# Up products of the experts from three float32r products, and maxima products in pairs

## The diff under test

From block 11 on each float32 up product is made of three float32r products: high part of the weights by high part of the block, high by low, and low by high. ScalarE makes the high parts of the weights of the next block, one quarter behind each silu, and of the block, behind the affine step; GpSimd subtracts to get the low parts of the weights; VectorE subtracts to get those of the block. The maxima products beside the blocks start at block 14, two in one go behind the gate half of units 0 and 2, in banks 7 and 0. The number of maxima products made beside the blocks stays 84. GpSimd loads the second pair of heads from block 18 on, between its subtractions.

```diff
-EARLY = 26
-EARLY_ROW = MAXMM + 8
+SPLIT_FROM = 11
+EARLY, EARLY_STEP = 14, 2
+EARLY_ROW = MAXMM // 2 + 4
...
+        def low_part(t, p, u):
+            pool.wait_ge(s_uh, UNITS * (t - SPLIT_FROM) + u + 1)
+            cols = slice(2 * u * P, 2 * (u + 1) * P)
+            nc.gpsimd.tensor_tensor(up_low[p][:, :, cols], w_up[p][:, :, cols], up_high[:, p, :, cols].bitcast(F32),
+                                    ALU.subtract).then_inc(s_ul, 1)
...
+            if isinstance(t, int) and t >= SPLIT_FROM:
+                act.wait_ge(s_hT, t + 1)
+                nc.scalar.copy(h_parts[:, p, 0], hT[p]).then_inc(s_hh, 1)
+
+        def high_part(t, p, u):
+            act.wait_ge(s_wu[p], 32 * (t // 2 + 1))
+            cols = slice(2 * u * P, 2 * (u + 1) * P)
+            nc.scalar.copy(up_high[:, p, :, cols], w_up[p][:, :, cols]).then_inc(s_uh, 1)
...
                 nc.scalar.activation(sil[u % 2], x2c[u % 2], ACT.Silu).then_inc(s_sl, 1)
+                if isinstance(t, int) and ahead and t + 1 >= SPLIT_FROM:
+                    high_part(t + 1, 1 - p, u)
...
                 max_product(n, 0, e, bank[7])
+                max_product(n, 0, e + 1, bank[0])
...
+            split = isinstance(t, int) and t >= SPLIT_FROM
+            if split:
+                pe.wait_ge(s_hl, t - SPLIT_FROM + 1)
...
+                    if split and j:
+                        pe.wait_ge(s_ul, UNITS * (t - SPLIT_FROM) + u + 1)
                     for i in range(2):
                         h0 = (2 * u + i) * P
-                        for c in range(DC):
+                        for m in range(3 * DC if split else 0):
+                            c = m // 3
+                            w = (up_high[:, p], up_high[:, p], up_low[p])[m % 3]
+                            ins = mm(bk[:, i * BLK:(i + 1) * BLK], w[:, j * DC + c, h0:h0 + P],
+                                     h_parts[:, p, int(m % 3 == 1), c, :], start=(m == 0), stop=(m == 3 * DC - 1))
+                        for c in range(0 if split else DC):
                             ins = mm(bk[:, i * BLK:(i + 1) * BLK], w_up[p][:, j * DC + c, h0:h0 + P], hT[p][:, c, :],
                                      start=(c == 0), stop=(c == DC - 1))
                     ins.then_inc(done, 1)
-                    if isinstance(t, int):
-                        beside(t, 2 * u + 1 - j)
+                    if isinstance(t, int) and j:
+                        beside(t, u)
...
+            if isinstance(t, int) and ahead and t + 1 >= SPLIT_FROM:
+                dve.wait_ge(s_hh, t + 2 - SPLIT_FROM)
+                V.tensor_tensor(h_parts[:, 1 - p, 1], hT[1 - p], h_parts[:, 1 - p, 0].bitcast(F32),
+                                ALU.subtract).then_inc(s_hl, 1)
```

More of the change, by code:

```diff
@@ L91, in token_tile, with early_use @@
     return token_chunk(k // 4) // P + k % 4
-EARLY = 26
-EARLY_ROW = MAXMM + 8
-def early_use(t, j):
-    i = 2 * UNITS * (t - EARLY) + j
-    if i < 0 or i > MAXMM + 4 * LEAD:
+SPLIT_FROM = 11
+EARLY, EARLY_STEP = 14, 2
+EARLY_ROW = MAXMM // 2 + 4
+def early_use(t, u):
+    i = UNITS // EARLY_STEP * (t - EARLY) + u // EARLY_STEP
+    if i < 0 or u % EARLY_STEP or i > MAXMM // 2 + 2 * LEAD:
         return None, 0, 0
@@ L106, in early_use @@
         return "R", 0, 0
-    return ("M", 0, i) if i < MAXMM else ("M", 1, i - MAXMM - (i > EARLY_ROW))
+    return ("M", 0, 2 * i) if i < MAXMM // 2 else ("M", 1, 2 * (i - MAXMM // 2 - (i > EARLY_ROW)))
 def ring_order():
@@ L163, in program @@
         pass
-    sb("output_rows", [P, 2 * TOK])
+    up_high = sb("up_high", [P, 2, 2 * DC, H], F32R)
     turned = sb("turned", [P, 4, S], F32R)
@@ L168, in program @@
     v_tiles = vall[:, :, :, :].rearrange("p (h b) t d -> p h (b t) d", b=B)
-    r1 = sb("r1", [P, 8192])
-    r2 = sb("r2", [P, 8448])
+    with nc.sbuf_tensor("r1", [P, 8192], F32) as r1:
+        pass
+    up_low = [sb("up_low0", [P, 2 * DC, H], F32R)]
+    sb("r1_rest", [P, 8192 - 2 * DC * H])
+    with nc.sbuf_tensor("r2", [P, 8448], F32) as r2:
+        pass
+    up_low.append(sb("up_low1", [P, 2 * DC, H], F32R))
+    sb("r2_rest", [P, 8448 - 2 * DC * H])
     cst = sb("cst", [P, C_ALL])
@@ L181, in program @@
     keep = sb("keep", [P, 2, NT])
-    r3 = sb("r3", [P, 8400])
+    with nc.sbuf_tensor("r3", [P, 8400], F32) as r3:
+        pass
+    h_parts = sb("h_parts", [P, 2, 2, DC, BLK], F32R)
+    sb("r3_rest", [P, 8400 - 4 * DC * BLK])
     mean, var, rstd, rstd2, t0, t1, t2 = (small[:, i, :] for i in range(7))
@@ L266, in program @@
     for i in range(2):
+        high[i], n = cut(r3, n, TC)
         hT[i], n = cut(r3, n, DC, BLK)
+    for i in range(2):
         x2c[i], n = cut(r3, n, 2, BLK)
         sil[i], n = cut(r3, n, 2, BLK)
-        high[i], n = cut(r3, n, TC)
     hid[1], n = cut(r3, n, HC, BLK)
@@ L311, in program @@
     s_his, s_los = [sem(f"high_stored{i}") for i in range(2)], sem("low_stored")
+    s_uh, s_ul, s_hh, s_hl = (sem(nm) for nm in ("up_high", "up_low", "block_high", "block_low"))
     s_kq0, s_kq = sem("first_pairs_loaded"), sem("pair_loaded")
@@ L568, in _ @@
         pool.wait_ge(s_los, 16 * 4 * NC)
[L569 to L572, removed]
+        ones_rows(0, 0)
+        load_pair(pool, 0, 0, s_kq0)
+        def low_part(t, p, u):
[3 more added lines that the diff above has]
+                                    ALU.subtract).then_inc(s_ul, 1)
+        for t in range(SPLIT_FROM, NBLK):
+            if t == SPLIT_FROM + 4:
+                pool.wait_ge(s_ul, UNITS * (t - SPLIT_FROM))
+                ones_rows(1, 2)
+            if t == SPLIT_FROM + 7:
+                pool.wait_ge(s_kq0, 16 * LOADS)
+                load_pair(pool, 1, 1, s_kq0)
+            for u in range(UNITS):
+                low_part(t, t % 2, u)
+        pool.wait_ge(s_ul, UNITS * (NBLK - SPLIT_FROM))
         pool.wait_ge(s_up, UNITS * (NBLK - 1))
@@ L733, in affine @@
             ins.then_inc(s_hT, 1)
+            if isinstance(t, int) and t >= SPLIT_FROM:
[5 more added lines that the diff above has]
+            nc.scalar.copy(up_high[:, p, :, cols], w_up[p][:, :, cols]).then_inc(s_uh, 1)
         def expert_block(t, p, ahead=True):
+            if isinstance(t, int) and t == SPLIT_FROM - 1:
+                for i in range(2):
+                    act.wait_ge(s_his[i], 16 * 2 * NC)
+                act.wait_ge(s_los, 16 * 4 * NC)
             for u in range(UNITS):
@@ L746, in _ @@
         expert_block(0, 0)
-        with act.Fori(0, (NBLK - 3) // 2) as i:
+        with act.Fori(0, SPLIT_FROM // 2 - 1) as i:
             for p in range(2):
                 expert_block(2 * i + 1 + p, 1 - p)
-        expert_block(NBLK - 2, 1)
+        for t in range(SPLIT_FROM - 2, NBLK - 1):
+            expert_block(t, t % 2)
         expert_block(NBLK - 1, 0, ahead=False)
@@ L906, in turn_block @@
                 pe.wait_ge(s_hT, t)
+            if isinstance(t, int) and t > EARLY:
+                kind, n, e = early_use(t - 1, UNITS - EARLY_STEP)
+                if kind == "M":
+                    pe.wait_ge(s_mr, MAXMM * n + e + 2)
             for a in range(BH):
@@ L921, in turn_rows, with beside @@
             tp(dst[0:2 * B * HT, 0:P], mparts.rearrange("p r j t -> p (r j t)"), ident).then_inc(s_rt, 1)
-        def beside(t, j):
-            kind, n, e = early_use(t, j)
+        def beside(t, u):
+            kind, n, e = early_use(t, u)
             if kind == "M":
-                if n > 0 and e == EARLY_ROW - MAXMM:
+                if n + e > 0:
+                    pe.wait_ge(s_mr, MAXMM * n + e)
+                if n > 0 and e == 2 * EARLY_ROW - MAXMM:
                     pe.wait_ge(s_rc, 1)
-                elif n + e > 0:
-                    pe.wait_ge(s_mr, MAXMM * n + e)
                 max_product(n, 0, e, bank[7])
+                max_product(n, 0, e + 1, bank[0])
             elif kind == "R":
-                pe.wait_ge(s_mr, EARLY_ROW)
+                pe.wait_ge(s_mr, 2 * EARLY_ROW)
                 turn_rows(0, bank[7])
         def up(t, p):
-            pe.wait_ge(s_hT, t + 1)
-            pe.wait_ge(s_wu[p], 32 * (half(t, p) + 1))
+            split = isinstance(t, int) and t >= SPLIT_FROM
+            if split:
+                pe.wait_ge(s_hl, t - SPLIT_FROM + 1)
+            else:
+                pe.wait_ge(s_hT, t + 1)
+                pe.wait_ge(s_wu[p], 32 * (half(t, p) + 1))
             for u in range(UNITS):
@@ L976, in _ @@
             expert_block(t, t % 2)
-        with pe.Fori(1, EARLY // 2 - 1) as i:
+        with pe.Fori(1, SPLIT_FROM // 2) as i:
             for p in range(2):
                 expert_block(2 * i + 1 + p, 1 - p)
-        pe.wait_ge(s_kq0, 16 * LOADS)
-        for t in range(EARLY - 1, NBLK - 1):
+        for t in range(SPLIT_FROM, NBLK - 1):
+            if t == EARLY:
+                pe.wait_ge(s_kq0, 16 * LOADS)
             expert_block(t, t % 2)
@@ L1379, in beside @@
                 max_read(n, e, 7)
+                max_read(n, e + 1, 0)
             elif kind == "R":
```

(14 more changed lines are left out.)

## What the kernel has to compute

```python
def _expert(x, g, b, W1, b1, W2, b2, Wo, bo):
    x = _layernorm(x, g, b)
    x1 = x @ W1 + b1
    x2 = jnp.clip(x @ W2 + b2, -20.0, 20.0)
    hidden = jnp.clip(x1 * (x2 * jax.nn.sigmoid(x2)), -10000.0, 10000.0)
    return jnp.clip(hidden @ Wo + bo, -10000.0, 10000.0)
...
scores = jnp.einsum('bhqd,bhkd->bhqk', q, k)
probs = jax.nn.softmax(scores, axis=-1)
out = jnp.einsum('bhqk,bhkd->bhqd', probs, v)
...
x = x + attention(xn) + experts(xn)
```

## Where the time went without the edit

| | value |
|---|---|
| median of three executions | 2521.38 us |
| the profiled execution, its own time | 2523.32 us |
| its span in the trace | 2521.5 us |
| TensorE products (PE) busy | 2403.8 us, 95% |
| weight loads (PEld) busy | 1369.6 us, 54% |
| VectorE (DVE) busy | 1967.7 us, 78% |
| ScalarE (ACT) busy | 1230.9 us, 49% |
| GpSimd (POOL) busy | 298.6 us, 12% |
| mean granted TensorE clock | 0.991 of full speed |
| chain that ended last, by engine | PE 78%, DVE 15%, issue 3% |
| chain that ended last, lines of the up products (L949) | 16% + 5% |
| chain that ended last, down products (L962) | 11% |

### Its profile

How to read it: one execution, slowest core, us unless ns; L and a number is a source line. 1 busy time by engine, 2 the same in 40 slices (tenths; PEclk the granted TensorE clock), 3 DMA queues, 4 the chain that set the end, 5 groups by cost and what they waited for, 6 DMA issues and landing times.

```text
span 2521.5 us, 37243 instructions
## 1 busy us (share of the span) xinstructions
PE 2403.8 (95%) x13046; PEld 1369.6 (54%) x13046; DVE 1967.7 (78%) x3834; ACT 1230.9 (49%) x1507; POOL 298.6 (12%) x338
## 2 busy tenths in 40 slices
PE   5788999999999999999999999999999999999999
PEld 4547888888887777843333333333333333333335
DVE  6686765555556666589999999999999999999974
ACT  2631111111111111167777777777777777777773
POOL 1276740000000000000000000000000421440000
PEclk9898999999999999999999999999999999999999
DMA  7038895555553444301011101101130430441002
GB/s 266 28 134 307 305 253 175 175 175 175 175 175 118 154 138 150 105 5 26 1 26 26 23 4 27 26 1 26 26 89 5 60 47 14 60 60 18 9 2 67
DMA packets 136554, 230.49 MB, mean 91 GB/s; under 512 B 22465, under 2 KB 105313, under 8 KB 133217
## 3 DMA queue, kind: packets, MB, share of 16 engines
q1 hardware_dynamic: 115856, 190.52, 25.9%
q0 software_dynamic: 18176, 36.75, 6.1%
q10 hardware_dynamic: 2384, 1.40, 0.2%
HBM read 178.22 MB, written 49.88 MB: 90 GB/s over the span
## 4 chain that ended last, share of the span: by engine, by line
PE 78%; DVE 15%; issue 3%; POOL 2%; DMA 1%; ACT 0%; DVEq 0%; ACTq 0%; SPq 0%; POOLq 0%
PE bank L915 20%; PE bank L1027 19%; PE sc L949 16%; DVE r L1353 13%; PE bank L962 11%; PE bank L949 5%; PE sc L1012 2%; PE sc L833 1%; POOL slot_rows L529 1%; POOL slot_rows L535 1%; PE sc L909 1%; PE bank L1001 1%; PE sc L1080 1%; DMA r<-in_L_attn_x_dram 1%; PE bank L828 1%
## 5 line engine op out<-in xcount | busy, mean ns | idle before, releaser
L1353 DVE TENSOR_REDUCE r<-bank 128x1 f32<-128x512 f32 x2048 | 1282.1, 683 | 99.8 <-PE bank L915 96.3
L764 ACT ACTIVATE r<-sc 128x1024 f32<-128x1024 f32 x1024 | 992.2, 1021 | 404.6 <-PE sc L1012 402.9
L915 PE MATMUL bank<-turned 48*128 48x512 f32 x2048 | 735.3, 473 | 48.6 <-DVE r L1353 15.3
L915 PEld LDWEIGHTS bank<-turned 48*128 48x128 f32 x2048 | 292.2, 183 | 744.7 <-DVE r L1353 651.6
L1027 PE MATMUL bank<-r 128*17 128x512 f32 x4096 | 539.1, 598 | 0.1
L1012 PE MATMUL sc<-turned 50*128 50x512 f32 x2048 | 459.9, 403 | 2.1 <-ACT r L764 0.9
L741 ACT ACTIVATE r<-r 128x512 f32<-128x512 f32 x156 | 98.3, 630 | 717.4 <-DVE r L1314 717.4
L949 PE MATMUL sc<-r 128*128 128x256 f32 x1872 | 437.6, 384 | 2.6 <-issue 1.2
L949 PEld LDWEIGHTS sc<-r 128*128 128x128 f32 x1872 | 353.5, 191 | 63.0 <-issue 14.6
L1012 PEld LDWEIGHTS sc<-turned 50*128 50x128 f32 x2048 | 275.9, 186 | 21.4 <-ACT r L764 10.1
L962 PE MATMUL bank<-r 128*128 128x256 f32 x1248 | 275.8, 379 | 0.0
(11 more groups left out here) (162 smaller groups left out, 1113.1 us busy)
## 6 DMA issues: line engine op xcount, KB each, us to landing
r<-in_L_ffn_W_dram SPq DMA_DIRECT2D x78, 1024.0 KB, 6.9
r<-in_L_ffn_Wo_dram SPq DMA_DIRECT2D x39, 1024.0 KB, 5.4
turned<-qk_parts SPq DMA_DIRECT2D x168, 128.0 KB
slot_rows<-qk SPq DMA_DIRECT2D x13, 771.0 KB, 16.6
r<-slot_rows SPq DMA_DIRECT2D x39, 256.0 KB, 5.4
slot_out<-r SPq DMA_DIRECT2D x39, 256.0 KB, 2.2
qk_parts<-r POOLq DMA_DIRECT2D x32, 256.0 KB, 6.1
qk_parts<-qk POOLq DMA_DIRECT2D x32, 256.0 KB, 5.7
```

Source lines behind the costliest of these rows:

```text
L764: nc.scalar.activation(pexp[kt % 2][s], sc[s], ACT.Exp).then_inc(s_exp, 1)
L915: mm(dst, qT[p][r * HR:r * HR + SROWS, q0:q0 + P], kT[p][r * HR:r * HR + SROWS, k * 512:(k + 1) * 512], start=True, stop=True).then_inc(s_ ...
L1353: V.tensor_reduce(mx[:, r, t, k:k + 1], bank[held], AX_X, ALU.max).then_inc(s_mr, 1)
```

## Measured

The edit hardly moved the run time (+0.3%).

| | before | after |
|---|---|---|
| median of eight executions each | 2523.89 us | 2531.43 us |
| lowest to highest | 2519.66 to 2528.19 us | 2526.77 to 2535.89 us |
| ratio after to before, 95% interval | | 1.003 (1.0017 to 1.0043) |
| span of the profiled execution | 2521.5 us | 2529.6 us |

The account below looks back on a forecast made before the run. The prediction took TensorE as the limit and summed 2521.4 - 87 (float32r up products) - 19 (paired maxima) + 22 (VectorE stalls) = 2437 us. It predicted 2438 us, range 2412 to 2482.

Parts of the forecast that it names:

- a block ahead and off the path: Splitting of weights and block into high and low parts: claimed to run a block ahead, off the path; no cost entered.
- TensorE is the limit where the change acts: Blocks without maxima: TensorE busy 21.00 of 21.00 us, VectorE 11.88, ScalarE 3.38; a block takes 21.16 us.
- the float32r up products would stand 0.112 us apart and save 3.1 us in each block: Up products: 96 instructions take 10.7 us instead of 13.8 for 64; 28 blocks give 87 us.
- the rival by which products would wait for their loads (2625 us): Up products: each waits for its 0.19 us weight load, 4.4 us more per block, near 2625 us; chance of slower 0.10.
- maxima products in pairs would give back 19 us: Maxima beside the blocks: one alone costs 0.63 us; 84 as 42 pairs at 0.8 us give back some 19 us.
- VectorE would need 17 to 18 us in a block and stall TensorE by about 1 us in each of 22 blocks: Blocks 14 to 35: VectorE's added work in a 19.5 us block stalls TensorE through two-deep buffers, 22 us in all.

## Afterwards

### Why the prediction was wrong

The main cause of the result: GpSimd's 112 subtractions of 2.37 us, which the plan had a block ahead and off the path, stop VectorE's clips from SBUF to SBUF for their whole length. The two clips take 0.43 us undisturbed; their means over the whole kernel rose from 0.49 and 0.51 us to 1.17 and 1.08 us, TensorE waited 74.5 us for VectorE and ran part of the time at half clock. With GpSimd's subtractions left out, ScalarE copying the weights into the place of the low parts, and all else as in the change, the kernel took 2435.5 us, a ratio of 0.964 to the kernel before, where the change itself has 1.003. With all of GpSimd's work in place but both clips reading their input out of PSUM, where each took 0.69 us and none waited, it took 2464.7 us.

Point by point:

- That TensorE is the limit where the change acts: right. It was busy for all of a window before, and saving on it gave 3.6% once nothing else stood in the way.
- That the float32r up products would stand 0.112 us apart and save 3.1 us in each block: right in kind, somewhat too good. Twelve take 1.42 us, 0.118 us each, so 96 take 11.4 us. Without GpSimd's subtractions a block took 18.73 us, where it had taken 21.16 before the change: 2.43 us less, so 28 blocks give 68 us for the 87 forecast. The estimate rested on a row of instructions of half the length, and that was the right kind of row: a full weight load of about 0.19 us is hidden behind the product before it, and the rival by which products would wait for their loads (2625 us) did not come true.
- That maxima products in pairs would give back 19 us: about right. Before, a block with eight maxima took 26.12 us, so each cost (26.12 - 21.16) / 8 = 0.62 us, 52 us for all 84. Without GpSimd's subtractions, two pairs cost 20.18 - 18.73 = 1.45 us, 0.73 us a pair, 31 us for all 42 pairs. The difference is 21 us.
- That VectorE would need 17 to 18 us in a block and stall TensorE by about 1 us in each of 22 blocks, 22 us in all: this is the step that failed. The term measured 94.6 us, the difference between the spans with and without GpSimd's subtractions (2529.6 and 2435.0). The delay came in all 28 blocks beside which GpSimd subtracts: 1.1 us in the first, 21.84 - 18.73 = 3.1 us in the others without maxima and, but for the last with maxima (2.5 us), 2.9 to 5.2 us with them; the lost clock is in these figures. VectorE's work was not too much: without GpSimd's subtractions it was busy for 308 of 420 us, 14.8 us of a block of 20.18. The forecast took VectorE's surplus from a window average of the kernel before (14.89 us busy beside GpSimd, 11.88 without) and treated it as a mild slowing of everything. It was the wait of single instructions for whole ones of GpSimd, and the trace of the kernel before already had it (start us, us, engine, line, operation):

```profile
304.54 0.54 POOL L551 DMA_DIRECT2D qk_parts<-r  x1 [0.30 <-POOL r L549]
304.76 1.92 DVE L1314 TENSOR_SCALAR r<-r 128x512 f32<-128x512 f32 x1
305.10 1.28 POOL L552 TENSOR_TENSOR qk<-qk,r 128x512 fp32r<-128x512 f32 x1
```

This clip ended 0.30 us behind GpSimd's subtraction. It began 0.34 us ahead of it, but while GpSimd was issuing a DMA; which of the two held it at first, no row tells. Of the 351 instructions of this form before the change, 36 took over 0.5 us, and all of them ended 0.26 to 0.30 us behind a GpSimd instruction. With subtractions twice as long the waits grew too, and they lay in the loop in which VectorE frees TensorE's banks.
- That the splitting is a block ahead and off the path: right for its data (no wait of TensorE is put down to GpSimd) and wrong for its engine's side effect. In the kernel before with only these subtractions added, on unused data, the time rose by 0.9% (0.7 to 1.1%), 25 us, though TensorE had its old, longer products.
- The clock was not in the sum. Behind a wait of 2.4 us TensorE ran at 0.50 of full clock for 2.6 us (behind another of 2.45 us it did not), and the mean of the blocks with maxima was 0.96; this costs some 21 us by estimate. With the subtractions left out, and also with the clips reading out of PSUM, it was 1.00 from 480 to 900 us, so it is a consequence of the waits.

The sum, with what was measured: 2522 - 68 - 21 = 2433 us without GpSimd's subtractions (measured 2435.5). The waits (74.5 us) and the clock (21 us) then take back all of it, and the change ends at 0.3% above the kernel before. That it ends so near is chance: a gain of 89 us and a loss of 95 us cancel.

### What to carry to other kernels

Before work is moved to an idle GpSimd, look at which instructions of VectorE go from SBUF to SBUF, and take the maximum, not the mean, of their durations wherever GpSimd is busy: one that ends a fixed moment behind a GpSimd instruction was blocked by it. Price the move, in VectorE's time, as up to the whole length of GpSimd's instruction for each clip that meets it. What the kernel then pays depends on the slack of the engine that VectorE serves: 112 subtractions cost 25 us beside the longer float32 products and 95 us beside the shorter float32r ones. If GpSimd must do the work, a slower instruction of VectorE that reads PSUM can be the cheaper one: clips of 0.69 us that never wait, in place of clips of 0.43 us that do, made the changed kernel 2.7% faster.

### What the runs showed of the hardware

- A clip of VectorE from SBUF to SBUF (128x512, float32) needs 0.43 us alone and up to 2.56 us beside a GpSimd subtraction of 2.35 us; its end then lies 0.28 to 0.30 us behind GpSimd's. The same clip out of PSUM takes 0.69 us, beside GpSimd as well. The reductions (0.68 us) and the steps that read PSUM (0.47 us) keep their durations too, but for one such step of 0.65 us. A subtraction of VectorE with two sources in SBUF (128x512) does not: 1.38 us beside GpSimd's for 0.68.
- GpSimd itself did not get slower by it: its subtraction has a mean of 2374 ns beside blocked clips and 2376 ns beside clips out of PSUM.
- float32r products of 128x256 with a full weight load follow each other every 0.118 us; of float32 products, each of two instructions, one instruction follows the other every 0.215 us. Three float32r products in place of one float32 product are thus 18% cheaper here (0.355 us for 0.43).
- A float32r maxima product alone between float32 products costs 0.62 us, and two together between float32r products 0.73 us.
- TensorE's granted clock fell to 0.50 (1.2 GHz) behind 13 of 21 waits of 2.4 us and not behind the others; with waits of at most 1.1 us, in the kernel whose clips read PSUM, it stayed at 1.00 from 480 to 900 us.
